# First attention layer: GpSimd instead of VectorE subtracts the low halves of Q's and K's stacks

**Profiler page.** How to read it: one execution, slowest core, us unless ns; L and a number is a source line. 1 busy time by engine, 2 the same in 40 slices (tenths; PEclk the granted TensorE clock), 3 DMA queues, 4 the chain that set the end, 5 groups by cost and what they waited for, 6 DMA issues and landing times. The chain is left out here.

```text
span 6118.1 us, 77390 instructions
## 1 busy us (share of the span) xinstructions
PE 4578.6 (75%) x28836; PEld 2581.7 (42%) x28836; DVE 4078.3 (67%) x9293; ACT 2495.0 (41%) x5579; POOL 983.7 (16%) x725
## 2 busy tenths in 40 slices
PE   5614766666585667766666799589997989997998
PEld 2302333333342333433333355355654555653354
DVE  5989888888825988888888221567765367764123
ACT  3614666666703666666667000123333023333000
POOL 1101101111001111011110000244332144431000
PEclk8656666666696666666666899789999989999999
DMA  1000000000021000000000400200002100003201
GB/s 48 8 1 8 10 4 9 10 9 4 32 82 42 8 10 9 9 5 9 9 4 32 138 38 0 103 20 28 20 28 93 62 20 28 20 25 116 92 0 55
DMA packets 99583, 190.60 MB, mean 31 GB/s; under 512 B 8691, under 2 KB 58483, under 8 KB 98165
## 3 DMA queue, kind: packets, MB, share of 16 engines
q1 hardware_dynamic: 99188, 185.49, 8.7%
HBM read 135.13 MB, written 50.33 MB: 30 GB/s over the span
## 5 line engine op out<-in xcount | busy, mean ns | idle before, releaser
L918 ACT ACTIVATE junk<-a_arena 128x1024 bf16<-128x1024 f32 (+6 forms) x1792 | 1458.3, 816 | 383.8 <-DVE a_arena L1070 350.1
L742 PE MATMUL bank<-KS,QS 96*128 96x512 f32 (+2 forms) x704 | 343.6, 571 | 541.8 <-DVE a_arena L1010 266.9
L784 PE MATMUL bank<-QS,KS 97*128 97x512 f32 x576 | 403.9, 701 | 294.3 <-ACT a_arena L926 294.3
L926 ACT ACTIVATE a_arena<-bank 128x512 f32<-128x512 f32 x576 | 327.7, 591 | 606.3 <-PE bank L789 518.1
L1801 DVE TENSOR_REDUCE b_arena<-bank 128x1 f32<-128x512 f32 (+3 forms) x768 | 400.6, 554 | 260.4 <-PE bank L1491 146.3
L1688 ACT ACTIVATE b_arena<-bank 128x512 f32<-128x512 f32 (+3 forms) x768 | 339.8, 491 | 481.3 <-PE bank L1519 268.1
L1264 POOL TENSOR_TENSOR a_arena<-a_arena,halves 128x4 f32<-128x4 f32 (+1 forms) x64 | 117.9, 1841 | 2499.1 <-DVE a_arena L1028 2499.1
L809 PE MATMUL bank<-a_arena 128*32 128x128 f32 x4608 | 335.5, 403 | 238.4 <-DVE a_arena L1152 236.1
L1883 POOL CAST QK_B<-b_arena 32x1024 fp32r<-32x1024 f32 x256 | 418.3, 1634 | 559.8 <-DVE b_arena L1784 525.1
L241 PE MATMUL bank<-f_all 128*128 128x512 f32 x1024 | 483.2, 594 | 0.0
L1010 DVE TENSOR_SCALAR_CACHE_REDUCE a_arena<-bank 128x1024 f32<-128x1024 f32 (+6 forms) x448 | 356.4, 823 | 112.0 <-PE bank L743 82.5
(11 more groups left out here) (231 smaller groups left out, 8609.1 us busy)
## 6 DMA issues: line engine op xcount, KB each, us to landing
b_arena<-in_b_w SPq DMA_DIRECT2D x48, 512.0 KB, 3.2
a_arena<-n_L_attn_a_hidden_states SPq DMA_DIRECT2D x32, 512.0 KB, 3.6
f_all<-x SPq DMA_DIRECT2D x32, 512.0 KB, 12.2
b_arena<-x SPq DMA_DIRECT2D x32, 512.0 KB, 4.2
f_all<-in_f_w SPq DMA_DIRECT2D x8, 1184.0 KB, 10.7
a_arena<-in_a_wq SPq DMA_DIRECT2D x16, 512.0 KB, 3.4
ot<-a_arena SPq DMA_DIRECT2D x128, 64.0 KB, 1.7
a_arena<-in_a_wo SPq DMA_DIRECT2D x16, 512.0 KB, 6.9
```

The lines of the kernel that those rows point to most:

```text
L742: pe.matmul(dst[:, c:c + w], q, keys[:, c:c + w], start=True, stop=(c + w < n))
L784: pe.matmul(dst.rearrange("p (h n) -> p h n", h=HG), a_KS[0:97, par, kt * P:kt * P + P], a_QS[0:97, par, :, i * P:i * P + P], start=True, ...
L918: act.activation(a_junk[:, m % 2, 0:n], a_S[:, K % 2, where], ACT.Sign, bias=a_t[:, K % 2, k, x:x + 1], scale=-1.0, accum_out=a_acc[:, K % ...
```

**Old kernel.**

| what | value |
|---|---|
| time, median of 3 runs | 6128.2 us (6125.04 to 6138.61) |
| profiled execution, its own time | 6119.94 us |
| profiled execution, span | 6118.1 us |
| VectorE busy, whole span | 4078.3 us (67%) |
| TensorE busy, whole span | 4578.6 us (75%) |
| GpSimd busy, whole span | 983.7 us (16%) |
| VectorE busy in 61 to 3190 us (about the first attention) | 2557.60 us of 3129 |
| GpSimd busy in 61 to 3190 us | 348.52 us of 3129 |

**Task.**

```python
q = (hidden_states @ Wq.T).reshape(B, Sq, H, HD).transpose(0, 2, 1, 3)
...
k = jnp.repeat(k, rep, axis=1)
v = jnp.repeat(v, rep, axis=1)
qr = apply_rope(q, cos, sin)
kr = apply_rope(k, cos, sin)
draft = jnp.einsum('bhqd,bhkd->bhqk', qr, kr)
...
_, draft_indices = jax.lax.top_k(draft, num_remain)   # num_remain = 128
...
scores = jnp.einsum('bhqd,bhkd->bhqk', qr, kr) / np.sqrt(HD).astype(np.float32) + mask
attn = jax.nn.softmax(scores, axis=-1)
out = jnp.einsum('bhqk,bhkd->bhqd', attn, v)
```

**Modification.** The function by which VectorE subtracted the low halves, and its three calls, are gone. GpSimd makes the same eight subtractions of a group (four of 32x1024 for Q, four of 32x256 for K) in its function for the high halves, right behind the eight copies of Q and of K. VectorE's rotation of the next group, which overwrites their sources, now also waits for the low halves of the group before.

```diff
@@ rope(it, m), VectorE
                 dve.wait_ge(a["pj_free"], AT_PJ["p", it, m + 1] + 1)
                 dve.wait_ge(a["high"], 16 * it)
+                dve.wait_ge(a[("low_q", "low_k")[m]], 4 * it)
                 step(dve.stream_shuffle(sh, x, QK_ROPE["half"]))
...
-            def low_halves(it, m):
-                x, sh = ((a_NX, a_SH), (a_KX, a_KSH))[m]
-                if it >= 2:
-                    dve.wait_ge(a["pv_full"], 4 * (it - 1))
-                for h in range(HG):
-                    rows = slice(HD * h, HD * h + HD)
-                    if m == 0:
-                        dst = a_QS[HD:2 * HD, it % 2, h, :]
-                    else:
-                        dst = a_KS[2 * HD:3 * HD, it % 2, 256 * h:256 * h + 256]
-                    dve.tensor_tensor(dst, x[rows, :], sh[rows, :], ALU.subtract).then_inc(a[("low_q", "low_k")[m]], 1)
...
                 for m in range(2):
                     rope(b * NG, m)
-                    low_halves(b * NG, m)
                 scores_out(K0)
...
-                    if K % 4 == 3 and more:
-                        low_halves(K // 4 + 1, 0)
-                        low_halves(K // 4 + 1, 1)
                     next_step(K, 2)
@@ stack_high(it, m), GpSimd
                 pool.wait_ge(a["pool"], POOL_AT["high", it, m, 2 * HG - 1] + 1)
                 pool.sem_inc(a["high"], 8)
+                src = (a_NX, a_KX)[m]
+                for h in range(HG):
+                    rows = slice(HD * h, HD * h + HD)
+                    if m == 0:
+                        dst = a_QS[HD:2 * HD, it % 2, h, :]
+                    else:
+                        dst = a_KS[2 * HD:3 * HD, it % 2, 256 * h:256 * h + 256]
+                    pool.tensor_tensor(dst, src[rows, :], x[rows, :], ALU.subtract).then_inc(a[("low_q", "low_k")[m]], 1)
```

**After the run.** About level: a run takes 0.26% more time than it did.

The kernel became slightly slower, by 0.26%: 6145.4 us (median of 9 runs, 6137.23 to 6156.23) against 6131.85 us for the kernel before timed beside it (9 runs, 6123.5 to 6138.61). The ratio is 1.0026, 95% interval 1.0015 to 1.0036. The profiled execution of the changed kernel has a span of 6135.4 us, 17.3 us more than before.

A forecast was written before the change was run, and what follows sets the result against it. The prediction took VectorE to set the pace in the first attention layer. Gaining 14 x 3 = 42 us in the steps and losing 18 us at the batch starts gave 24 us gained: 6104 us, range 6062 to 6148.

The forecast's parts named there:

- removing the subtractions frees VectorE's chain by 7 us a step: In the 14 steps preparing a next group, taking the subtractions off VectorE pulls its whole chain ahead by about 7.0 us.
- GpSimd is in time: In the steps, GpSimd finishes K's copies and low halves near 769 us, a few us before VectorE would take the scores.
- the batch starts lose 9 us each: At each batch's start nothing hides GpSimd's chain, so moving the subtractions there loses 2 x 9 = 18 us.
- Both of its terms: At each batch start: subtractions add 11.9 us, less about 3 because VectorE no longer disturbs GpSimd's copies.
- the term for the disturbance: In the 14 steps, GpSimd's 12 us of subtractions cost VectorE an estimated 4 us, leaving net 3 us a step.
- the sum: Over the kernel: 14 x 3 = 42 us gained in the steps, 18 us lost at batch starts, 24 us gained.
- strongest way to end slower: Contention stretches GpSimd's subtractions to about 3.3 us and VectorE's loss to 7 us; starts' cost remains, about 6148 us.

**Why the prediction was wrong.**

**What held: removing the subtractions frees VectorE's chain by 7 us a step.** The fourth step is the one of each group in which VectorE's subtractions stood, 14 in all. With no subtractions in them on any engine, it fell from 51.80 to 44.85 us, 6.95 us; the prediction had 7.0. (The whole kernel took 6256.64 us then, because other scores sent VectorE into longer repairs, about 224 us more; that does not touch the fourth steps.)

**What held: GpSimd is in time.** The prediction said that GpSimd would have the stacks done a little before VectorE takes the scores. In the changed kernel TensorE waits 0.79 us for GpSimd's last subtraction, which ends at 779.05 us in the step shown, and after it 3.83 us for VectorE, which takes the scores from 785.77 us on.

**What held: the batch starts lose 9 us each.** Nothing hides GpSimd there. Its chain grew from 16.7 to 25.6 us in both starts, 2 x 8.9 = 17.8 us; the prediction had 2 x 9. Both of its terms held: the subtractions took 9.54 + 3.09 us, and the copies of Q got 3.7 us faster because VectorE no longer subtracted beside them.

**What failed: the term for the disturbance.** The prediction set 4 us a step for what GpSimd's subtractions cost VectorE, scaled from how the mask runs beside GpSimd's copies (2.9 us lost in 11.72 us). Measured, it is 6.2 us: with GpSimd subtracting in addition to VectorE, the fourth step grew from 51.80 to 57.98 us and the kernel to 6218.47 us, 1.0155 of the kernel before. So 0.77 us a step was left instead of 3, which is 11 us over 14 steps instead of 42.

The price was low already for the copies. The prediction counted four masks beside them and added a little for others, but in the kernel before the change other VectorE instructions were slowed there too: an 8-column one took 0.90 us, where its neighbours take 0.17, and two 768-wide ones took 1.92 us, against 1.15 just ahead of the copies, which begin at 738.12 us:

```profile
736.77 1.15 DVE L1085 TENSOR_SCALAR a_arena<-a_arena 128x768 f32<-128x768 f32 x2
738.00 0.17 DVE L1038 TENSOR_TENSOR a_arena<-a_arena 128x8 f32<-128x8 f32 x1
...
738.27 0.90 DVE L1040 TENSOR_TENSOR a_arena<-a_arena 128x8 f32<-128x8 f32 x1
739.10 1.92 DVE L1085 TENSOR_SCALAR a_arena<-a_arena 128x768 f32<-128x768 f32 x2
```

With these the copies cost VectorE 2.9 + 0.7 + 0.8 = 4.4 us. Scaled to 12.3 us of subtractions that is 4.6 us, still short of 6.2.

The scaling failed because the loss does not go by GpSimd's busy time. It goes by which VectorE instructions fall beside which GpSimd instruction: one that contends waits until that instruction ends, whatever its own size. An add of 8 columns took 2.29 us instead of 0.17 beside subtractions of 2.34 us, and 0.67 us when these were cut into pieces; two of the four 384-wide instructions took a whole subtraction between them. The maxima over one operand took 1.81 us for two beside the subtractions, as before, and were not touched. One operand alone is no sign of safety, though: the 384-wide instructions, which multiply one tensor by a scalar per partition, did wait. The Trainium skill, "SBUF — State Buffer", section "Who interferes with whom", says the same: the port pair that the two engines share is an exclusive lock held for the whole instruction, and a VectorE instruction with one SBUF input outside the two-port modes does not contend. The trace agrees with both, by the 2.29 us of the add and the 1.81 us of the maxima.

**What the sum did not have: the 11 us of the fourth steps did not reach the total.** With the starts alone given back to VectorE, the steps' gain lies between 8 us and a loss of 3 us by the interval of the ratio, so the 11 us did not come in full. In the profiled executions the first steps of the 14 groups became 0.51 us longer (40.55 against 40.04 us), the second 0.19, the third 0.03, so the four steps together gained nothing (0.04 us a group). How much of this is the change's doing is not shown: the first steps took 40.36 us also where VectorE kept its subtractions and GpSimd made them as well, and 40.41 us with the starts given back, so the one profile before has the shortest of all.

In the first step behind the step shown, VectorE waits 3.48 us for TensorE, 3.13 before, because TensorE's projection takes 9.13 us instead of 8.78. From 3.5 to 4.0 us after the projection's first product (809.46 us before, 816.21 after), the granted clock was 1.00 before and 0.50 after, that is 2.4 and 1.2 GHz (windows of the trace: us, busy of PE, PEld, DVE, ACT, POOL, granted clock, DMA share, GB/s; first before, then after):

```profile
812.96:813.46 0.50, 0.50 (x3) 0.26 (x2) 0.50 (x2) 0.00 (x0) 0.00 (x0) 1.00 0.00 0
```

```profile
819.71:820.21 0.50, 0.50 (x2) 0.34 (x1) 0.50 (x2) 0.00 (x0) 0.00 (x0) 0.50 0.00 0
```

Why the clock came later was not tested, and it explains 0.35 us of this one step.

**The main cause.** The kernel is 13.6 us slower (6145.4 against 6131.85 us, ratio 1.0026, 1.0015 to 1.0036) because the subtractions of the two batch starts, 8.9 us each, now stand on GpSimd's exposed chain, while in the steps GpSimd's blocking takes 6.2 of the 6.95 us that VectorE was relieved of, and the small rest does not show in the total. With the starts alone given back to VectorE the kernel took 6126.55 us against 6125.78, ratio 0.9996 (0.9987 to 1.0005): no difference. The last step of the first attention begins 16.9 us later in the changed kernel than before, and 1.8 us earlier with the starts given back.

**The likeliest loss had been named.** The prediction's strongest way to end slower was that contention eats the full 7 us of a step and leaves the cost of the starts, 6148 us. In its outcome that is nearly what happened, but not by the way it was put: GpSimd's subtractions were not stretched (2.33 to 2.37 us for all 64 of Q); VectorE alone paid.

**What to carry to other kernels.**

Moving work from VectorE to GpSimd is not free for VectorE. Look in the timeline for what VectorE runs beside the new GpSimd instructions, and charge each instruction that was seen to wait up to the length of one GpSimd instruction; here these were small instructions of two operands and 384-wide multiplications by a scalar per partition, and together they lost 6.2 us of the 6.95 us freed. Place such work beside VectorE instructions that were not touched, here the maxima over one operand (1.81 us for two in either kernel) and the reciprocal that reads PSUM (1.74 us before, 1.73 after), and leave it on the faster engine where nothing hides it, as at the batch starts.

**What the runs showed of the hardware that was not expected.**

A VectorE instruction of 8 columns, 0.17 us by itself, can take 2.29 us beside GpSimd's 32x1024 subtraction. The blocking is not one-sided in every case: whole subtractions of 32x1024 kept 2.33 to 2.37 us, but pieces of 32x256 took 0.81 us on the mean for Q against 0.72 for K, and 16 of them 13.02 us in a step against 11.26 at the first start. GpSimd's eight copies of Q took 8.94 us at a start without VectorE's subtractions beside them, 12.63 with them.
